# Shorter stretches of value products, and a later output projection, in the last two phases of a cross-attention layer

**Profile.** One profiled execution on the slowest core, in us unless ns is written; L12 is line 12 of the kernel. 1 busy time (PEld: TensorE's weight loads), 2 busy tenths in 40 slices (PEclk: granted clock), 3 DMA queues, 4 the chain that ended last, 5 costly groups with the idle time before them and its releaser, 6 DMA issues.

```text
span 470.2 us, 6794 instructions
## 1 busy us (share of the span) xinstructions
PE 440.7 (94%) x2534; PEld 264.0 (56%) x2534; DVE 300.7 (64%) x360; ACT 313.3 (67%) x389; POOL 373.2 (79%) x252
## 2 busy tenths in 40 slices
PE   5999999999999999999999999999999999899682
PEld 4674555555465666556565656555565656344341
DVE  2766566666576665657476665767776668744857
ACT  3346776776768677777778677776778677665320
POOL 4509766989889879898889879898889869877855
PEclk9999999999999999999999999999999999979986
DMA  7530203002030201202030201202030101000011
GB/s 223 179 91 1 70 2 91 2 13 68 0 103 1 79 1 40 65 7 75 1 103 0 82 0 39 65 11 70 0 103 1 59 0 35 25 11 1 19 48 45
DMA packets 19371, 21.51 MB, mean 46 GB/s; under 512 B 3340, under 2 KB 16524, under 8 KB 19340
## 3 DMA queue, kind: packets, MB, share of 16 engines
q1 hardware_dynamic: 19052, 20.04, 13.9%
q10 hardware_dynamic: 288, 1.05, 0.8%
HBM read 19.79 MB, written 1.29 MB: 45 GB/s over the span
## 4 chain that ended last, share of the span: by engine, by line
PE 60%; POOL 18%; DVE 7%; ACT 7%; issue 6%; DMA 1%; POOLq 0%; SPq 0%; ACTq 0%; DVEq 0%
PE heads L598 16%; PE st L583 13%; POOL ksum L382 12%; PE pair L546 8%; PE single L502 6%; PE single L526 4%; PE pair L526 4%; PE pair L502 2%; POOL o_norm L388 2%; PE pair L629 2%; PE single L607 2%; ACT st L772 2%; DVE piece L872 2%; ACT probs L762 2%; DVE y L940 1%
## 5 line engine op out<-in xcount | busy, mean ns | idle before, releaser
L382 POOL TENSOR_TENSOR ksum<-ksum,probs 128x1024 f32<-128x1024 f32 x90 | 214.5, 2384 | 50.6 <-ACT probs L762 43.9
L872 DVE TENSOR_REDUCE piece<-pair 128x2 f32<-128x1024 f32 x120 | 147.1, 1225 | 97.1 <-PE pair L546 97.1
L762 ACT ACTIVATE probs<-st 128x1024 f32<-128x1024 f32 x128 | 124.5, 1023 | 80.4 <-PE st L583 76.7
L772 ACT ACTIVATE st<-seed 128x1024 f32<-128x1024 f32 x118 | 118.8, 1030 | 0.6 <-DMA seed<-maxima 0.6
L598 PE MATMUL heads<-probs,v 128*64 128x512 f32 x512 | 118.9, 605 | 0.1
L598 PEld LDWEIGHTS heads<-probs,v 128*64 128x64 f32 x512 | 34.1, 138 | 63.5 <-issue 57.1
L546 PE MATMUL pair<-k_hi,q_hi 64*128 64x512 f32 x240 | 60.0, 496 | 4.7 <-DVE piece L872 1.9
L546 PEld LDWEIGHTS pair<-k_hi,q_hi 64*128 64x128 f32 x240 | 22.6, 184 | 59.9 <-DVE piece L872 27.0
L911 DVE RECIPROCAL den<-den 128x128 f32<-128x128 f32 x60 | 52.5, 918 | 4.4 <-ACT den L747 4.3
L583 PE MATMUL st<-q_hi,k_hi 64*128 64x512 f32 x256 | 51.8, 400 | 1.7 <-ACT st L772 1.5
L583 PE MATMUL st<-q_hi,k_lo 64*128 64x512 f32 x256 | 51.3, 396 | 0.0
(11 more groups left out here) (147 smaller groups left out, 664.2 us busy)
## 6 DMA issues: line engine op xcount, KB each, us to landing
seed<-maxima SPq DMA_DIRECT2D x15, 512.0 KB, 3.9
wqk_raw<-in_L_xattn_W_qs SPq DMA_DIRECT2D x16, 128.0 KB, 3.6
wqk_raw<-in_L_xattn_W_ks SPq DMA_DIRECT2D x16, 128.0 KB, 4.0
wv_raw<-in_L_xattn_W_vs SPq DMA_DIRECT2D x8, 256.0 KB, 4.6
wo_raw<-in_L_xattn_fc_w SPq DMA_DIRECT2D x16, 128.0 KB, 2.0
ctx_raw<-in_ctx SPq DMA_DIRECT2D x3, 512.0 KB, 6.6
y<-in_x ACTq DMA_DIRECT2D x1, 512.0 KB, 3.8
ctx_raw<-in_ctx ACTq DMA_DIRECT2D x1, 512.0 KB, 6.0
```

Source lines behind the costliest of these rows:

```text
L382: eng.tensor_tensor(ksum[n % 2][:, :, :], left[:, :, :], probs[c % 4][:, :, :], ALU.add).then_inc(ksum_done, 1)
L762: nc.scalar.activation(probs[c % 4][:, :, :], st[c % 2][:, :].rearrange("p (h q) -> p h q", h=2), ACT.Exp).then_inc(exp_done, 1)
L772: nc.scalar.activation(st[c % 2][:, :].rearrange("p (h q) -> p h q", h=2), seed[n % 2][:, :, :], ACT.Copy).then_inc(seeded, 1)
L872: nc.vector.tensor_reduce(piece[n % 2][:, half, :, qt], sweep_banks(s)[:, :].rearrange("p (h k) -> p h k", h=2), AX.X, ALU.max, negate=Tru ...
```

**Old kernel.**

- median of 3 executions: 472.1 us (468.49 to 472.11)
- profiled execution, its span: 472.27 us, 470.2 us
- TensorE matmul busy: 440.7 us (94%)
- GpSimd, ScalarE, VectorE busy: 373.2, 313.3, 300.7 us (79, 67, 64%)
- span 401 to 428 us: TensorE busy, granted clock: 24.13 us of 27, 0.87
- span 440 to 455 us: TensorE busy, granted clock: 10.61 us of 15, 0.89

**Task.**

```python
qh = (q @ W_qs).reshape(B, Lq, 16, 64)
kh = (k @ W_ks).reshape(B, Lk, 16, 64)
vh = (v @ W_vs).reshape(B, Lk, 16, 64)
attn = softmax(einsum('bqhd,bkhd->bhqk', qh, kh) / sqrt(64))
out = einsum('bhqk,bkhd->bqhd', attn, vh).reshape(B, Lq, 1024)
x = out @ fc_w + fc_b + residual
return (x - mean(x)) * rsqrt(var(x) + 1e-5) * ln_g + ln_b
```

**Patch.** In phases 14 and 15 the products with v come two key tiles at a time behind each run of scores, one run later than before: the last two tiles of phase 14 are multiplied in phase 15. Key tiles 2 and 3 of phase 14 are begun on TensorE (with a second masked row of maxima) and no longer by ScalarE. The sums of phase 14 move behind run 1 of phase 15, its reciprocals are spread over phase 15, and its output projection (`project_out(LAST - 1)`) moves from in front of the last run of scores to behind the sums of phase 15. GpSimd's gain and shift of the first batch comes earlier, behind `normalise(13)`.

```diff
-BEGUN = (0, 1) + tuple(range(KT * LAST, KT * PHASES))
+BEGUN = (0, 1, KT * (LAST - 1) + 2, KT * (LAST - 1) + 3) + tuple(range(KT * LAST, KT * PHASES))
+ROWS = {0: 0, LAST - 1: 1, LAST: 2}
...
@@ gpsimd
             for n in range(PHASES):
                 if n >= 2:
                     normalise(n - 2)
+                if n == LAST:
+                    gain_and_shift()
...
             normalise(LAST - 1)
             split_wo(LAST - 1)
             heads_lo(LAST - 1)
-            gain_and_shift()
             split_wo(LAST)
@@ tensor, begin_scores
+                elif c % 4 == 2 and c < KT * LAST:
+                    eng.wait_ge(negrow_done, 2)
                 elif c % KT == 0:
-                    eng.wait_ge(negrow_done, 2)
+                    eng.wait_ge(negrow_done, 3)
@@ tensor
+            def two_values(n, kt):
+                times_v(KT * n + kt)
+                times_v(KT * n + kt + 1)
+
             for n in range(PHASES):
                 run(n, 0)
...
+                if n == LAST - 1:
+                    max_rows(n)
                 if n == LAST:
-                    denominators(n - 1)
+                    two_values(n - 1, 6)
                 run(n, 1)
-                half_values(n, 1)
-                if 0 < n < LAST:
+                if n >= LAST - 1:
+                    two_values(n, 0)
+                else:
+                    half_values(n, 1)
+                if n:
                     denominators(n - 1)
                 run(n, 2)
...
                 if n == LAST - 1:
                     max_rows(LAST)
-                if n == LAST:
-                    project_out(n - 1, 0)
-                    project_out(n - 1, 1)
+                if n >= LAST - 1:
+                    two_values(n, 2)
                 run(n, 3)
-                half_values(n, 3)
+                if n >= LAST - 1:
+                    two_values(n, 4)
+                else:
+                    half_values(n, 3)
+            two_values(LAST, 6)
             denominators(LAST)
+            project_out(LAST - 1, 0)
+            project_out(LAST - 1, 1)
             for t in range(QT):
                 project_out_last(t)
@@ scalar
                 if n:
                     keep_heads(n - 1)
-                if n == LAST:
-                    keep_denominators(n - 1)
...
-                if 0 < n < LAST:
+                if n:
                     keep_denominators(n - 1)
                 exps(c + 4)
                 exps(c + 5)
-                if n == LAST:
-                    heads_hi(n - 1)
...
                 seed_scores(c + 9)
+                if n == LAST:
+                    heads_hi(n - 1)
@@ vector
                 swept(("left", 0), ("right", 0))
+                if n == LAST - 1:
+                    mask_max(n)
                 adds(1, 1)
...
-                if n == LAST:
-                    for t in range(QT):
-                        reciprocals(n - 1, t)
...
-                if 0 < n < LAST:
+                if n:
                     reciprocals(n - 1, 0)
                     reciprocals(n - 1, 1)
                 adds(5, 1)
...
                 if n == LAST:
                     add_y(n - 2, 1)
-                    add_y(n - 1, 0)
-                    add_y(n - 1, 1)
+                    reciprocals(n - 1, 2)
+                    reciprocals(n - 1, 3)
                 adds(6, 2)
...
             reciprocals_last(3)
+            add_y(LAST - 1, 0)
+            add_y(LAST - 1, 1)
             for t in range(QT):
                 add_y_last(t)
```

More of the change, by code:

```diff
@@ L97, in uses_in_order @@
             order += [(("k", n + 2, 0), (0,)), (("k", n + 2, 1), SINGLE)]
-        if n == LAST:
-            order += [(("den", n - 1), SINGLE)]
+        if n == LAST - 1:
+            order += [(("max", n), SINGLE)]
         order += swept("left", 1) + swept("right", 1) + swept("extra", 1)
-        if 0 < n < LAST:
+        if n:
             order += [(("den", n - 1), SINGLE)]
@@ L111, in uses_in_order @@
             order += [(("max", LAST), (1,))]
-        if n == LAST:
-            order += [(("out", n - 1, 0), (1,)), (("out", n - 1, 1), (0,))]
         order += swept("left", 3) + swept("right", 3) + swept("extra", 3)
-    order += [(("den", LAST), SINGLE)]
+    order += [(("den", LAST), SINGLE), (("out", LAST - 1, 0), (0,)), (("out", LAST - 1, 1), (1,))]
     return order + [(("out", LAST, t), (t % 2,)) for t in range(QT)]
@@ L249, in emptied @@
                 "out": lambda: (y_done, 2 * n + key[2] + 1),
-                "max": lambda: (negrow_done, 1 + (n == LAST)),
+                "max": lambda: (negrow_done, ROWS[n] + 1),
                 "sweep": lambda: (piece_done, n + 1),
@@ L551, in max_rows @@
                 to = take(("max", n))
-                eng.wait_ge(wide_done, 1 + (n == LAST))
+                eng.wait_ge(wide_done, ROWS[n] + 1)
                 nc.tensor.transpose(to[:, 0:P], negmax_wide[:, :], ident[:, :]).then_inc(aux_done, 1)
@@ L892, in widen_max @@
                 eng.wait_ge(neg_done, n + 1)
-                if n:
+                if n == LAST - 1:
                     eng.wait_ge(aux_done, USE["max", 0] + 1)
+                elif n:
+                    eng.wait_ge(aux_done, USE["max", n - 1] + 1)
                 nc.vector.tensor_copy(negmax_wide[:, :].rearrange("p (h c) -> p h c", h=2)[:, :, 0:QT],
@@ L900, in mask_max @@
                 eng.wait_ge(aux_done, USE["max", n] + 1)
-                if n:
+                if n == LAST:
+                    eng.wait_ge(st_done, KT * (LAST - 1) + 4)
+                elif n:
                     eng.wait_ge(st_done, 2)
@@ L1030, in _ @@
                         turn_max(n + 1)
-                    else:
-                        widen_max(LAST)
+                    if n + 1 >= LAST - 1:
+                        widen_max(n + 1)
                 if PAIRS + 2 <= n < PAIRS + 2 + QT:
```

**Estimate beforehand.** The prediction took the last phases as bound by TensorE and GpSimd alternating, each waiting in fixed order. 6.2 us saved less 1.4 us of additions gave 4.8 us, other terms zero together: 467.1 us, range 463.0 to 471.0.

**After the run.** The edit hardly moved the run time (+0.42%).

| | before | changed |
|---|---|---|
| median of 20 executions each | 470.06 us (468.39 to 472.11) | 472.02 us (469.0 to 473.58) |
| ratio, 95% interval | | 1.0042 (1.0028 to 1.0057) |
| profiled execution, its span | 472.27 us, 470.2 us | 472.07 us, 470.2 us |

The forecast saving of 5 us did not come; the kernel is 0.4% slower. The forecast had set out from 472.1 us, the median of three executions of the kernel before; over 20 its median is 470.06 us. The first traces of both have the same span by chance: that of before was one of its slowest executions.

A forecast was written before the change was run, and what follows sets the result against it.

The forecast's parts named there:

- 6.2 us saved ahead of the last scores: Phase 15: TensorE's 3.88 us stall for pair 14's heads and the projection behind it go, so last scores begin 6.2 us earlier.
- this projection would come about 1 us later: GpSimd's gain and shift, two passes of about 2.4 us, moved into a 3.73 us wait, delay pair 13's projection about 1 us.
- the terms left at zero: Pair 13's delay, earlier phase 14 scores, ScalarE's copy wait, four more products, GpSimd's additions, waits and clock: together zero.
- The gain of phase 14: Shorter stretches of value products let phase 14's scores come earlier by about half of 5.02 us; GpSimd passes on some 2.
- its new waits: TensorE waits for GpSimd ahead of the projections of pairs 12 and 13, perhaps at a lower clock afterwards; no size given.
- The two additions in VectorE's tail: End of kernel: the last projection's two additions now stand in VectorE's tail, costing 2 x 0.69 = 1.4 us.
- The wait for ScalarE's copy in phase 14: Phase 14: a wait of 0.97 us for ScalarE's copy goes; counted among the terms set to zero together.
- The way to the other side: Late reciprocals of pair 14 delay GpSimd's last normalisation, lower clocks slow last scores: saving lost, 474 us; slower 0.07.

**Why the prediction was wrong.**

**The main cause.** The kernel did not get faster because the wait that the change removes came back one projection earlier. The change removes TensorE's wait of 3.88 us for the heads of pair 14, and puts GpSimd's gain and shift ahead of the head split of pair 13, so that TensorE waits 4.49 us for pair 13 instead, with two ready key tiles of products with v (1.9 us) behind that wait rather than in it. With gain and shift alone put behind pair 13's weight split, that wait fell to 1.01 us and the time from 472.0 to 468.8 us; with those products alone put ahead of the projections of pairs 12 and 13, in phases 14 and 15, the time was 466.95 us; with both, 466.6, against 470.2 for the kernel before beside these runs. So it is the order of the work around the removed wait that decided the outcome: with that order put right the changed kernel takes some 3.5 us less than the kernel before, and not 2.0 us more.

**The term that failed: 6.2 us saved ahead of the last scores.** The prediction took TensorE's wait for the heads of pair 14 and the projection behind it, 6.2 us together, as time by which the last scores would begin earlier, directly behind the projection of pair 13; that this projection would come about 1 us later it put with the terms left at zero. From GpSimd's normalisation of pair 13 to the last scores the kernel before took 17.3 us and the changed one 17.2 (in a second trace of each 17.9 and 17.2): 0.1 to 0.6 us saved instead of 6.2. The last scores began at 448.51 instead of 448.89, for three reasons.

- The projection of pair 13 came 2.96 us later counted from GpSimd's normalisation (12.41 against 9.45), not 1. The prediction compared gain and shift, 2 x 2.4 us, with a wait of 3.73 us; beside VectorE's additions the normalisation ahead of them took 2.27 us instead of 1.27 and the shift pass 3.25 instead of 2.38. (The head split behind them grew as well, from 1.27 to 2.24 us, but the last pass of the weight split shrank from 1.59 to 0.72.)
- Two key tiles of products with v, 1.9 us, stand between that projection and the last scores. The diff shows it; the sum had no term for it.
- Behind the wait TensorE ran at the lower of its two clocks (granted 0.50, which is 1.2 GHz, from 443.74 to 446.57): the 12 products took 2.8 us, against 1.7 before (441.02 to 442.69, granted 1.00).

From projection to last scores it took 4.77 us where the prediction had 1.7 and the kernel before 7.87: 3.1 us saved, against 2.96 us lost in front of it.

**The base.** The forecast set out from 472.1 us, the median of three executions, where 20 give 470.06. So the change itself was missed by 6.8 us (4.8 saved against 2.0 lost), more than the 4.9 us between 467.1 and 472.02 us. The forecast is also 0.2 us under 472.1 less 4.8, for which the prediction names no term.

**The terms left at zero together.** The gain of phase 14 and its new waits were not worth nothing but cost about 1.6 us: with phase 14 alone put back the kernel took 470.75 us instead of 472.02, a ratio to before of 1.0009 instead of 1.0042. TensorE reached the projection of pair 12 early, waited 3.21 us for its weight split, and only then did the products with v and the last scores of the phase; GpSimd, which is the bound there, waited 2.58 us for their exponentials. Both waits had been foreseen as possible, with no size.

**What held.** The two additions in VectorE's tail cost 1.22 us, where the prediction had 1.4. The wait for ScalarE's copy in phase 14 went. That GpSimd and TensorE bound the end in turns was right as well, and is why a wait taken out in one place came back in another. The way to the other side that the prediction named (late reciprocals of pair 14, in front of two weight splits and the head split) was not the one that came: GpSimd did wait 5.59 us for those reciprocals, but TensorE's own work between 446.6 and 455.1 us ended the chain.

**What stays open.** The stages that the traces cut account for 0.2 and 2.7 us in the two pairs of traces, and the clock behind short waits moves single traces by 1 us and more, so the 2 us are divided between phase 14 and the rest by the medians alone. Whether a reordering of this kind would have helped the kernel before as well, without the change, no run tried; so how much of the 3.5 us is the removed wait's own is not shown.

**What to carry to other kernels.**

When a wait is taken out of an engine with a fixed order, follow what the engine reaches next: the gain is only the time up to the next thing that isn't ready. Put work that is ready in front of a product that waits for another engine, and put work that nobody waits for (here the gain and shift of the other batch) behind the piece that someone waits for, even if it seems to fit a gap. A gap in a trace can be filled only up to the moment when what ended it becomes ready, and with the durations that the pass will have beside its new neighbours.

**What the runs showed of the hardware.**

Passes of GpSimd and additions of VectorE over two SBUF tensors stretch each other. A head split of 128x512 took 1.27 us while VectorE stood idle (kernel before, at 418.12) and 2.24 us beside VectorE's additions (changed kernel, at 439.21). The additions there took 7.29 us for three, 2.43 each, where one took 1.16 us while GpSimd waited:

```profile
435.24 7.29 DVE L946 TENSOR_TENSOR ksum<-ksum,probs 128x1024 f32<-128x1024 f32 x3 [2.79 <-ACT probs L778]
...
444.13 1.16 DVE L946 TENSOR_TENSOR ksum<-ksum,probs 128x1024 f32<-128x1024 f32 x1
```

The Trainium skill, "SBUF — State Buffer", section "SBUF: two separate sides", says that the two engines share a port pair that one instruction holds as a whole while the other blocks, for VectorE operations with two SBUF inputs too, against a GpSimd operation that reads SBUF; the traces agree that both grow, the split by 1.0 us and each addition by 1.3. That one of the two waits as a whole they do not show.

TensorE's clock behind the same short wait was not the same in each execution. Behind the wait of 0.97 or 0.98 us in phase 14 the 16 products with v took 5.02 and 4.21 us in two traces of the kernel before (granted 0.72 and 0.86 over them), and 3.65 us (granted 1.00) in the run with phase 14 put back, which has the same wait. At the start, too, the same program took two courses. The first projection of q in the changed kernel, and a sweep behind it, in the first trace and in the second:

```profile
9.43 1.22 PE L502 MATMUL pair<-xT_hi,wqk_hi 128*128 128x512 f32 x2 [0.38 <-POOL wqk_lo L347]
...
22.63 0.50 PE L546 MATMUL st<-k_hi,q_hi 64*128 64x512 f32 x2 [0.31 <-DVE piece L886]
```

```profile
9.32 0.73 PE L502 MATMUL pair<-xT_hi,wqk_hi 128*128 128x512 f32 x2 [0.66 <-POOL wqk_lo L347]
...
20.89 0.50 PE L546 MATMUL st<-k_hi,q_hi 64*128 64x512 f32 x2 [0.31 <-DVE piece L886]
```

The same two products took 1.22 us in the one and 0.73 in the other, and the sweep came 1.7 us later. The granted clock reads 1.00 over this stretch in both traces, so that the clock was behind it is not shown. The 1.7 us are nearly as much as this change moved, far from where it acts; so a comparison of two single traces should be made from an event shortly ahead of the change, not from the start of the span.
